# Softmax maxima and sums of a grouped cross-attention with keys on partitions, and the order of its key slot

**Profile.** How to read it: one execution, slowest core, us unless ns; L and a number is a source line. 1 busy time by engine, 2 the same in 40 slices (tenths; PEclk the granted TensorE clock), 3 DMA queues, 4 the chain that set the end, 5 groups by cost and what they waited for, 6 DMA issues and landing times. The chain is left out here.

```text
span 4667.5 us, 76549 instructions
## 1 busy us (share of the span) xinstructions
PE 3802.5 (81%) x29326; PEld 3240.4 (69%) x29326; DVE 2847.0 (61%) x5805; ACT 2037.0 (44%) x3358; POOL 1131.9 (24%) x761
## 2 busy tenths in 40 slices
PE   7999359997999896999998577787878777787767
PEld 5777248886887895878776446676767676666656
DVE  6788554445665445666665655666666666665566
ACT  5788223333443443777776343333333333333313
POOL 2333013330000231111110152322323232222322
PEclk9999669998999997999999789999999999999987
DMA  4333035530000433232331281111111111111102
GB/s 130 109 108 94 27 90 171 164 93 1 1 1 1 136 103 124 93 137 95 135 113 73 81 134 35 35 35 40 48 44 35 35 41 37 35 35 35 35 1 72
DMA packets 179693, 328.09 MB, mean 70 GB/s; under 512 B 76606, under 2 KB 153086, under 8 KB 166198
## 3 DMA queue, kind: packets, MB, share of 16 engines
q1 hardware_dynamic: 179334, 323.19, 22.6%
HBM read 258.13 MB, written 65.03 MB: 69 GB/s over the span
## 5 line engine op out<-in xcount | busy, mean ns | idle before, releaser
L703 DVE CUSTOM_DVE_ANT_0 xh_soft<-xh_s,xh_mask 128x500 f32<-128x500 f32 x768 | 487.1, 675 | 147.6 <-PE xh_s L615 141.7
L1474 POOL TENSOR_TENSOR xg_added<-xg_soft 125x1344 f32<-125x1344 f32 x64 | 196.1, 3063 | 1152.3 <-PE xg_t L1318 583.9
L625 PE MATMUL xh_t<-tables,xh_soft 128*125 128x128 f32 x3072 | 408.6, 284 | 26.0 <-ACT xh_probsT L875 19.7
L625 PEld LDWEIGHTS xh_t<-tables,xh_soft 128*125 128x125 f32 x3072 | 367.4, 190 | 83.0 <-issue 40.9
L868 ACT ACTIVATE xh_soft<-xh_soft,xh_neg_max 128x1500 f32<-128x1500 f32 x256 | 393.7, 1542 | 20.6 <-DVE xh_neg_max L711 20.6
L875 ACT ACTIVATE xh_probsT<-xh_t 125x512 f32<-125x512 f32 x640 | 338.7, 599 | 100.0 <-PE xh_t L625 99.8
L1379 DVE SCALAR_TENSOR_TENSOR xg_soft<-xg_s,xg_rstd,xgw_maskT 125x224 f32<-125x224 f32 x768 | 280.9, 442 | 74.1 <-PE xg_s L1286 61.7
L902 POOL TENSOR_TENSOR xh_ctx_low<-xh_ctxT,xh_ctx_high 128x1000 fp32r<-128x1000 f32 x90 | 209.9, 2349 | 452.7 <-ACT xh_ctx_high L855 449.1
L1439 ACT ACTIVATE xg_values<-xg_s 125x512 f32<-125x512 f32 x192 | 114.2, 595 | 460.0 <-PE xg_s L1272 460.0
L1387 DVE TENSOR_REDUCE xg_tops<-xg_soft 125x224 f32<-125x2688 f32 x64 | 306.9, 4795 | 8.4
L1310 PE MATMUL xg_o<-xg_soft,xg_values 125*128 125x224 f32 x1536 | 304.4, 355 | 7.2 <-ACT xg_soft L1448 7.2
(11 more groups left out here) (527 smaller groups left out, 10399.3 us busy)
## 6 DMA issues: line engine op xcount, KB each, us to landing
xh_ctxT<-ctxT SPq DMA_DIRECT2D x32, 1500.0 KB, 8.6
xh_values<-ctx SPq DMA_DIRECT2D x16, 1500.0 KB
x_ctxT<-ctxT SPq DMA_DIRECT2D x16, 1500.0 KB, 22.0
x_ctx_rows<-ctx SPq DMA_DIRECT2D x16, 1500.0 KB
ctx_parts<-xh_ctx_high SPq DMA_DIRECT2D x16, 1500.0 KB, 10.9
ctx_parts<-xh_ctx_low SPq DMA_DIRECT2D x16, 1500.0 KB, 14.2
xgw_ctx_high<-ctx_parts SPq DMA_DIRECT2D x45, 500.0 KB, 4.0
xgw_ctx_low<-ctx_parts SPq DMA_DIRECT2D x45, 500.0 KB, 4.9
```

The source lines that it names most:

```text
L625: mm = pe.transpose(bank[0:KC, i * 128:(i + 1) * 128], soft[m % 8][:, n * KC:(n + 1) * KC], ident)
L703: v.tensor_tensor_reduce(soft[m % 8][:, j * THIRD:(j + 1) * THIRD], bank[:, 0:THIRD], add, 1.0, -3.0e38, ALU.add, ALU.max, tops[g % 2][:, ...
L1474: g.tensor_tensor(added[:, :, :], soft[m % 2][:, 0:HALF, :], soft[m % 2][:, HALF:NKC, :], ALU.add).then_inc(s["added"], 1)
```

**Old kernel.**

- median of 3 runs: 4677.05 us (4676.64 to 4680.58)
- profiled execution: 4669.33 us, span 4667.5 us
- busy over the span: PE 81%, DVE 61%, ACT 44%, POOL 24%
- busy from 3060 to 4490 us (13.3 batches): PE 1133.87, DVE 901.62, ACT 465.17, POOL 431.34 of 1430 us; granted clock 0.93
- one slot's VectorE products of 224 columns: 0.39 us
- one matmul record of BC (two for one matmul) / of SM (two): 0.44 us / 0.35 us
- GpSimd's four additions of a group: 3.06, 1.62, 0.67, 0.66 us

**Task.**

```python
def _L3_xattn_ref(hidden_states, encoder_hidden_states, attention_mask, Wq, bq, Wk, bk, Wv, bv, Wo, qn_w, kn_w):
    q = (hidden_states @ Wq + bq).reshape(b, s, 16, 128).transpose(0, 2, 1, 3)
    k = (encoder_hidden_states @ Wk + bk).reshape(b, se, 4, 128).transpose(0, 2, 1, 3)
    v = (encoder_hidden_states @ Wv + bv).reshape(b, se, 4, 128).transpose(0, 2, 1, 3)
    k, v = jnp.repeat(k, 4, axis=1), jnp.repeat(v, 4, axis=1)
    q, k = _rmsnorm(q, qn_w), _rmsnorm(k, kn_w)
    scores = jnp.einsum('bhsd,bhed->bhse', q, k) * (1.0 / np.sqrt(128)) + attention_mask[:, None, :, :]
    probs = jax.nn.softmax(scores, axis=-1)
    out = jnp.einsum('bhse,bhed->bhsd', probs, v)
    return out.transpose(0, 2, 1, 3).reshape(b, s, 16 * 128) @ Wo
```

**Change tried.** The reduction over the 12 chunks becomes four elementwise maxima, 6, 3, 1 and 1 chunks long. The sums are no longer spread over all partitions by the matmul SM: it leaves them on the query rows (two matmuls of two columns), VectorE inverts 112x2 numbers and multiplies them into a diagonal, a second matmul (RB) spreads the inverses, ScalarE copies them out, and VectorE multiplies them in later (DV). GpSimd's sum buffer is doubled. In the key slot the total is taken directly behind the second exponential instead of after all keys, and the weighing stands one value tile later.

```diff
@@ -1128,25 +1128,33 @@
         plan += [("K", (0, j, g)) for g in range(4)] + [("N", (0, j)), ("NT", (0, j))]
     for b in range(B):
         n = 4 * b
-        plan += [("S", n)] + [("W", n - 1), ("SM", n - 1)] * (b > 0) + [("MT", n)] + values(b, 1, 0, 0) + [("BC", n)]
-        plan += values(b, 1, 0, 1) + [("E", (n, 0))] + values(b, 1, 1, 0) + [("E", (n, 1))] + values(b, 1, 1, 1)
+
+        def closing(m):
+            return [("SM", m)], [("RB", m), ("DV", m)]
+
+        total, out = closing(n - 1) if b else ([], [])
+        plan += [("S", n)] + [("W", n - 1)] * (b > 0) + [("MT", n)] + total + values(b, 1, 0, 0) + [("BC", n)] + values(b, 1, 0, 1) + [("E", (n, 0))]
+        plan += out + values(b, 1, 1, 0) + [("E", (n, 1))] + values(b, 1, 1, 1)
         n += 1
-        plan += [("S", n), ("W", n - 1), ("MT", n)] + values(b, 1, 2, 0) + [("BC", n)] + values(b, 1, 2, 1) + [("E", (n, 0)), ("E", (n, 1))]
-        plan += [("Y", b // 2 - 1)] * (b > 0 and b % 2 == 0) + [("SM", n - 1)]
+        total, out = closing(n - 1)
+        plan += [("S", n), ("W", n - 1), ("MT", n)] + total + values(b, 1, 2, 0) + [("BC", n)] + values(b, 1, 2, 1)
+        plan += [("Y", b // 2 - 1)] * (b > 0 and b % 2 == 0) + [("E", (n, 0))] + out + [("E", (n, 1))]
         n += 1
-        plan += [("S", n), ("W", n - 1), ("MT", n)] + values(b + 1, 0, 0, 0) + [("BC", n)] + values(b + 1, 0, 0, 1) + [("E", (n, 0))]
-        plan += values(b + 1, 0, 1, 0) + [("E", (n, 1))] + values(b + 1, 0, 1, 1)
-        plan += [("SM", n - 1)]
+        total, out = closing(n - 1)
+        plan += [("S", n), ("W", n - 1), ("MT", n)] + total + values(b + 1, 0, 0, 0) + [("BC", n)] + values(b + 1, 0, 0, 1) + [("E", (n, 0))]
+        plan += out + values(b + 1, 0, 1, 0) + [("E", (n, 1))] + values(b + 1, 0, 1, 1)
         n += 1
         turn, shift, first, second = [("MT", n)], [("BC", n)], [("E", (n, 0))], [("E", (n, 1))]
         if b + 1 < B:
             k = [keys(b + 1, j, g) for j in range(3) for g in range(4)]
-            plan += [("S", n)] + k[0] + k[1] + k[2] + turn + k[3] + shift + k[4] + first + [("N", (b + 1, 0))] + k[5] + second
-            plan += [("NT", (b + 1, 0))] + k[6] + k[7] + k[8] + [("N", (b + 1, 1))] + k[9] + [("NT", (b + 1, 1))] + k[10] + k[11]
-            plan += [("N", (b + 1, 2)), ("W", n - 1), ("SM", n - 1), ("NT", (b + 1, 2))]
-            plan += values(b + 1, 0, 2, 0) + values(b + 1, 0, 2, 1)
+            plan += [("S", n)] + k[0] + k[1] + k[2] + turn + k[3] + shift + k[4] + first + [("N", (b + 1, 0))] + k[5] + second + [("SM", n - 1)]
+            plan += [("NT", (b + 1, 0))] + k[6] + k[7] + [("RB", n - 1)] + k[8] + k[9] + [("N", (b + 1, 1))] + k[10] + [("NT", (b + 1, 1))] + k[11]
+            plan += values(b + 1, 0, 2, 0) + [("N", (b + 1, 2)), ("W", n - 1), ("NT", (b + 1, 2)), ("DV", n - 1)] + values(b + 1, 0, 2, 1)
         else:
-            plan += [("S", n), ("W", n - 1)] + turn + shift + [("SM", n - 1)] + first + second + [("W", n), ("SM", n), ("Y", PAIRS - 1)]
+            total, out = closing(n - 1)
+            plan += [("S", n), ("W", n - 1)] + turn + total + shift + first + second + out
+            total, out = closing(n)
+            plan += [("W", n)] + total + out + [("Y", PAIRS - 1)]
     return plan
...
         soft = [st.sb(f"soft{i}", [KC, NKC, GROUP]) for i in range(2)]
-        tops = st.sb("tops", [KC, GROUP])
+        tops = st.sb("tops", [KC, HALF, GROUP])
         neg_max, diag = st.sb("neg_max", [2 * SQ, 2]), st.sb("diag", [2 * SQ, 2, 2 * SQ])
-        added = st.sb("added", [KC, HALF, GROUP])
+        over_sum, sum_diag = st.sb("over_sum", [2 * SQ, 2]), st.sb("sum_diag", [2 * SQ, 2, 2 * SQ])
+        added = [st.sb(f"added{i}", [KC, HALF, GROUP]) for i in range(2)]
         ones = st.sb("ones", [128, 128])
...
-            if op in ("MT", "BC", "SM", "N", "NT"):
+            if op in ("MT", "BC", "SM", "RB", "N", "NT"):
                 tb.number((op, at))
...
                     pe.wait_ge(s["sum_ready"], m + 1)
                     bank, filled = tb.take(pe, ("SM", m))
-                    pe.matmul(bank[:, 0:GROUP], ones[0:KC, :], added[:, 0, :], start=True, stop=True).then_inc(filled, 1)
+                    for i in range(2):
+                        mm = pe.matmul(bank[0:2 * SQ, 2 * i:2 * i + 2], added[m % 2][:, 0, i * 2 * SQ:(i + 1) * 2 * SQ], ones[0:KC, 0:2],
+                                       start=True, stop=True)
+                    mm.then_inc(filled, 1)
+
+                def spread_sums(m):
+
+                    pe.wait_ge(s["recip_ready"], m + 1)
+                    bank, filled = tb.take(pe, ("RB", m))
+                    pe.matmul(bank[:, 0:GROUP], ones[0:2 * SQ, :], sum_diag[:, :, :].rearrange("p i q -> p (i q)"),
+                              start=True, stop=True).then_inc(filled, 1)
 
...
                         v.wait_ge(s["masked"], HALF * (m + 1))
                         for i in range(HALF):
                             sb.copied(v, ("s", m, i))
-                        v.tensor_reduce(tops[:, :], soft[m % 2][:, :, :].rearrange("p k q -> p q k"), AX.X, ALU.max).then_inc(s["maxed"], 1)
+                        v.tensor_tensor(tops[:, :, :], soft[m % 2][:, 0:HALF, :], soft[m % 2][:, HALF:NKC, :], ALU.max).then_inc(s["compared"], 1)
+                        v.wait_ge(s["compared"], step())
+                        v.tensor_tensor(tops[:, 0:3, :], tops[:, 0:3, :], tops[:, 3:6, :], ALU.max).then_inc(s["compared"], 1)
+                        v.wait_ge(s["compared"], step())
+                        v.tensor_tensor(tops[:, 0, :], tops[:, 0, :], tops[:, 1, :], ALU.max).then_inc(s["compared"], 1)
+                        v.wait_ge(s["compared"], step())
+                        v.tensor_tensor(tops[:, 0, :], tops[:, 0, :], tops[:, 2, :], ALU.max).then_inc(s["maxed"], 1)
...
                     elif op == "SM":
                         bank, copied = tb.get(v, (op, at))
-                        v.reciprocal(recip[:, :], bank[:, 0:GROUP]).then_inc(copied, 1)
+                        v.reciprocal(over_sum[:, :], bank[0:2 * SQ, 0:4].rearrange("p (i k) -> p i k", i=2)[:, :, 0]).then_inc(copied, 1)
                         tb.copied(v, (op, at))
+                        if at:
+                            tb.filled(v, ("RB", at - 1))
+                        v.tensor_tensor(sum_diag[:, :, :], again(ident[0:2 * SQ, 0:2 * SQ], 2), spread(over_sum[:, :], 2 * SQ),
+                                        ALU.mult).then_inc(s["recip_ready"], 1)
+                    elif op == "DV":
+                        tb.copied(v, ("RB", at))
                         v.wait_ge(s["weighed"], at + 1)
                         if at:
                             v.wait_ge(s["out_done"], at)
...
-                    elif op == "SM":
+                    elif op == "RB":
+                        bank, copied = tb.get(a, (op, at))
+                        if at:
+                            ob.copied(a, at - 1)
+                        a.activation(recip[:, :], bank[:, 0:GROUP], ACT.Copy).then_inc(copied, 1)
+                    elif op == "DV":
                         b, g = at // 4, at % 4
...
                         g.wait_ge(s["exp_done"], 2 * m + 2)
-                        if m:
-                            tb.filled(g, ("SM", m - 1))
-                        g.tensor_tensor(added[:, :, :], soft[m % 2][:, 0:HALF, :], soft[m % 2][:, HALF:NKC, :], ALU.add).then_inc(s["added"], 1)
+                        if m >= 2:
+                            tb.filled(g, ("SM", m - 2))
+                        total = added[m % 2]
+                        g.tensor_tensor(total[:, :, :], soft[m % 2][:, 0:HALF, :], soft[m % 2][:, HALF:NKC, :], ALU.add).then_inc(s["added"], 1)
                         g.wait_ge(s["added"], step())
-                        g.tensor_tensor(added[:, 0:3, :], added[:, 0:3, :], added[:, 3:6, :], ALU.add).then_inc(s["added"], 1)
+                        g.tensor_tensor(total[:, 0:3, :], total[:, 0:3, :], total[:, 3:6, :], ALU.add).then_inc(s["added"], 1)
                         g.wait_ge(s["added"], step())
-                        g.tensor_tensor(added[:, 0, :], added[:, 0, :], added[:, 1, :], ALU.add).then_inc(s["added"], 1)
+                        g.tensor_tensor(total[:, 0, :], total[:, 0, :], total[:, 1, :], ALU.add).then_inc(s["added"], 1)
                         g.wait_ge(s["added"], step())
-                        g.tensor_tensor(added[:, 0, :], added[:, 0, :], added[:, 2, :], ALU.add).then_inc(s["sum_ready"], 1)
+                        g.tensor_tensor(total[:, 0, :], total[:, 0, :], total[:, 2, :], ALU.add).then_inc(s["sum_ready"], 1)
```

More of the change, by code:

```diff
@@ L1167, in grouped_attention @@
                    "made q_in parts_in0 parts_in1 parts_in2 keys_high squared masked var_ready rstd_ready maxed diag_ready shifted exp_done "
-                   "added sum_ready out_done weighed "
+                   "compared added sum_ready recip_ready out_done weighed "
```

(5 more changed lines are left out.)

**After the run.** Change in run time: -4.5%.

The changed kernel takes 4467.14 us (4463.52 to 4473.04, 3 runs) against 4677.05 us: a ratio of 0.9551, with a 95% interval of 0.9529 to 0.9572, or 210 us less. The changed stage itself, from the first maxima to the last, ran from 2823.6 to 4498.6 us and now runs from 2830.3 to 4298.6 us: 1675.0 us became 1468.3 us, so all of the gain lies in it.

The account below looks back on a forecast made before the run. TensorE was taken to bound the fourth attention wherever no wait stops it. Terms 180 + 96 + 16 - 32 - 10 = 250 us off the 4677 us before gave 4427 us, range 4370 to 4500 us.

Parts of the forecast that it names:

- The stall of the key slot: Where each batch makes the next keys, TensorE's 9.6 us wait and 2.5 us of slow clock go: 15 batches, 180 us gained.
- The maxima: In every group, four contiguous steps take 3.3 us instead of one 4.80 us reduction: 64 x 1.5 = 96 us gained.
- the way to a slower kernel: VectorE operations with both inputs in SBUF collide with GpSimd's additions and double to 6.4 us: about 4811 us; slower: 0.03.
- The small inverse: VectorE's 1.55 us reciprocal shrinks to about 0.6 with its diagonal, shortening slots with two value tiles: 16 us gained.
- its extra matmul: TensorE gets one more spreading matmul per group, about 0.5 us x 64: 32 us lost.

**Why the prediction was right in its sum and wrong in two of its terms.**

The forecast was 4427 us, between 4370 and 4500, and 4467 us was measured: 250 us less were forecast, 210 came. The main cause is the order of the list that all engines walk, above all the early total of a group in the key slot. With that order alone, one sum buffer, the old reduction and the old inverse, the kernel took 4431.13 us against 4683.11 us, a ratio of 0.9467 (0.9442 to 0.9492): 252 us, more than the whole change. Ending the key slot's stall by itself is worth 154 us of these, measured with two sum buffers and the old order.

**The stall of the key slot, forecast at 180 us: right in mechanism, some 26 us too large.** GpSimd held its sums back until a total that TensorE reached only after all keys; the inverse roots stood behind them, and TensorE waited 9.6 us a batch and then ran at a granted clock of 0.50. Afterwards that wait is gone, the clock there is 1.00, and the step through the key slot (from the maxima of the batch's last group to those of the next batch's first) went from 52.70 to 36.93 us. The forecast named two buffers and the early total together. Tried apart, two buffers alone, which end the stall and change nothing else, brought 154 us (4517.49 us, ratio 0.9669), while the changed kernel with one buffer took 4461.70 us, as much as with two: either ends the stall, and with the new order the second buffer does nothing. The wait itself was sized right: with two buffers alone TensorE's idle time in the key slot fell from 14.1 to 4.6 us. But that step became shorter by 11.4 us and not by 12.1, and the step before it became 0.9 us longer, at a granted clock of 0.92 instead of 0.96. Over 15 batches these are an estimated 10 and 13 us of the missing 26.

**What the order does beyond the stall was not in the forecast: some 90 us.** A batch takes 97.9 us with two buffers alone and 92.1 us with the order alone, 5.8 us x 16, and the ratios, 0.9669 and 0.9467, say the same. Of the 5.8 us, 3.1 lie in the key slot and 2.1 in the step before it. TensorE is idle 3.2 us a batch less and busy 2.6 us less, with its granted clock at 0.99 instead of 0.97. The timeline shows one of the places: in the last slot before the key slot VectorE in the old order waited 1.60 us for the total behind the last value tile and then spent 1.56 us on the inverse and 0.39 us on the product before it could take the next scores. In the new one the inverse runs in the gap that the spread maxima leave, and 0.38 us remain there, with a wait of 1.67 us for the scores behind them. What each move in the list brings by itself (the inverse ahead of the shift, the earlier total of the key slot, the weighing one value tile later), and how much only follows from the clock, no run separates.

**The maxima, forecast at 96 us, is the step that failed.** Four contiguous steps in place of one reduction were priced at 3.3 us, from rows in which VectorE read one of its two inputs from PSUM. They span 3.30 us only in the first group of a batch; in the others 4.78, 5.52 and 4.90 us, against 4.8 us for the one reduction, so TensorE's wait for them fell from 2.0 to 1.6 us a group only. Both inputs of these steps lie in SBUF, and GpSimd adds at that very time. With the reduction put back the changed kernel took 4486.42 us (ratio 0.9596, 0.9569 to 0.9622), without it 4467 us (0.9551, 0.9529 to 0.9572): about 20 us for the steps, with intervals that overlap at their ends, and with the sums in their wide form none that shows (ratio 0.9477 with the steps against 0.9467 with the reduction and one buffer). With GpSimd's additions cut to one small one, the four steps took 3.30 us in all 64 groups and the kernel 4356.63 us, ratio 0.9329: the collision costs 2.2 points, about 100 us. A batch became 7.3 us shorter, of which 5.3 are the shorter spans and 2.0 less busy time of TensorE, at a granted clock of 1.00 instead of 0.98. That both engines are slow when they read SBUF together is what the forecast gave as the way to a slower kernel; it came, with less than doubled spans, and the order outweighed it.

The timelines show the collision instruction by instruction. VectorE's steps of the second group of a batch in the kernel after (start us, us):

```profile
3317.61 2.39 DVE L1409 TENSOR_TENSOR xg_tops<-xg_soft 125x1344 f32<-125x1344 f32 x1
3320.03 1.20 DVE L1411 TENSOR_TENSOR xg_tops<-xg_tops 125x672 f32<-125x672 f32 x1
3321.27 0.73 DVE L1413 TENSOR_TENSOR xg_tops<-xg_tops 125x224 f32<-125x224 f32 x1
3322.03 0.39 DVE L1415 TENSOR_TENSOR xg_tops<-xg_tops 125x224 f32<-125x224 f32 x1
```

and GpSimd's additions beside them:

```profile
3316.98 1.61 POOL L1516 TENSOR_TENSOR xg_added<-xg_added 125x672 f32<-125x672 f32 x1
3318.67 1.85 POOL L1518 TENSOR_TENSOR xg_added<-xg_added 125x224 f32<-125x224 f32 x1
3320.60 1.15 POOL L1520 TENSOR_TENSOR xg_added<-xg_added 125x224 f32<-125x224 f32 x1
```

They take turns. The first maximum starts at 3317.61, while an addition runs to 3318.59, and ends 1.41 us after that, where it takes 1.56 us alone; the next addition, started at 3318.67, ends at 3320.52, half a microsecond after the maximum is through at 3320.00; and so on, until GpSimd is done at 3321.75 and the last step takes its 0.39 us again. The Trainium skill, SBUF — State Buffer, section "Who interferes with whom", has the rule: a VectorE instruction with two SBUF inputs contends with a GpSimd instruction that reads SBUF, and the ports that they share are an exclusive lock, so that the one that comes second waits. The trace agrees, with the 2.39 us for 1.56 and the 1.85 us for 0.67 above. It agrees on the other side too: beside the reduction, with its one input, the additions kept their 1.63, 0.67 and 0.66 us.

**The small inverse, forecast at +16 us because VectorE was taken to fill the slots with two value tiles, and its extra matmul, at -32 us: the loss was about right, the gain wasn't there.** With the sums spread and inverted in the old, wide form at the new places the kernel took 4435.94 us, ratio 0.9477, so the diagonal form costs 35 us. Of these an estimated 24 us are the matmul that spreads the inverses, 0.37 us a group in TensorE's stream between value tiles. VectorE's 1 us less a group (0.16 + 0.39 us for 1.55) was saved ahead of the shift, and there VectorE waits for the spread maxima anyway: 1.2 us in three groups of four in the changed kernel, and still 1.14 us with the old, long inverse in the slot before the key slot.

Together, in points of the time before: 5.33 for the order alone, less 0.74 for the diagonal inverse, less 0.10 that no run resolves, are the 4.49 measured, or 210 us. That the forecast's sum was close is luck: a gain of some 90 us that it missed stood against the 96 us that it gave to the maxima.

**What to carry to other kernels.**

Where all engines follow one list, look for the queue that holds unrelated work behind a late wait; moving the releasing step forward in the list can be worth more than a second buffer, and makes it needless: here 252 us for the order against 154 us for the buffer. Before an elementwise instruction with two SBUF inputs goes onto VectorE, see in the timeline what GpSimd does in that stretch: priced from rows where the other engine was idle or one input came from PSUM, it is priced too low, and both engines pay. An inverse made smaller is no gain where its engine waits anyway and a matmul must be added for it.

**What the hardware showed that was not expected.**

VectorE and GpSimd take turns by whole instructions once both read their operands from SBUF and VectorE has two of them. From 3000 to 4280 us of the kernel after 213 of the maxima and additions took over 0.04 us longer than alone, and each ended 0.13 to 0.16 us earlier than the end of the other engine's instruction plus its own time alone. A 224-column addition took 1.85 us instead of 0.67, a 672-column one up to 2.80 us instead of 1.62, a 672-column maximum up to 2.15 us instead of 0.86.

A sum over the partitions that moves two columns was no cheaper for TensorE than one that moves 224. The two narrow matmuls, four records with the sums as weights, took 0.53 us up to the second value matmul behind them; the wide one, two records with the sums as the moving side, took 0.51 us.
